# Causal attention inside a fused two-layer block: masks as 32x32 matmuls, one reduction and one exp per pair of score banks, maxima stacked every two units, and stacked queries added by VectorE

**Profiler page.** How to read it: one execution, slowest core, us unless ns; L and a number is a source line. 1 busy time by engine, 2 the same in 40 slices (tenths; PEclk the granted TensorE clock), 3 DMA queues, 4 the chain that set the end, 5 groups by cost and what they waited for, 6 DMA issues and landing times.

```text
span 432.6 us, 7579 instructions
## 1 busy us (share of the span) xinstructions
PE 370.8 (86%) x2866; PEld 229.5 (53%) x2866; DVE 256.8 (59%) x691; ACT 222.4 (51%) x415; POOL 93.7 (22%) x147
## 2 busy tenths in 40 slices
PE   0887966989898998999997989698888799699997
PEld 0644534656566555656575534345556465346637
DVE  2788776486775545622453597546683654778452
ACT  1497553895746776684616341386565324054120
POOL 3300068322824713250110121200000020010000
PEclk9999888999999999999999997799999978899999
DMA  8300000000004000000031000000000000000000
GB/s 292 130 0 2 0 0 2 1 2 2 0 2 144 5 2 0 2 2 2 2 104 62 0 2 0 2 0 2 3 2 3 0 2 0 0 2 0 26 0 24
DMA packets 4786, 8.90 MB, mean 21 GB/s; under 512 B 400, under 2 KB 3600, under 8 KB 4368
## 3 DMA queue, kind: packets, MB, share of 16 engines
q1 hardware_dynamic: 4752, 8.43, 5.6%
HBM read 7.90 MB, written 0.52 MB: 19 GB/s over the span
## 4 chain that ended last, share of the span: by engine, by line
PE 65%; DVE 16%; ACT 10%; issue 3%; POOL 3%; DMA 2%; SPq 0%; ACTq 0%; DVEq 0%
PE ps L513 5%; PE ps L639 5%; PE ps L895 4%; PE ps L488 4%; PE ps L915 4%; PE ps L651 3%; PE ps L897 3%; PE ps L772 3%; PE ps L718 2%; PE ps L557 2%; DMA cx<-in_ctx 2%; ACT regA L1124 2%; PE ps L662 2%; ACT regB L1068 2%; PE ps L476 2%
## 5 line engine op out<-in xcount | busy, mean ns | idle before, releaser
L1068 ACT ACTIVATE regA<-ps,shift,rnk 128x256 f32<-128x256 f32 x80 | 38.3, 576 | 9.4 <-PE ps L639 9.4
L1622 POOL TENSOR_TENSOR rnk<-ssq,half 128x8 f32<-128x8 f32 x24 | 40.6, 1691 | 2.0
L1607 POOL TENSOR_SCALAR rtmp<-mv 128x2 f32<-128x2 f32 x24 | 6.1, 253 | 142.9 <-DVE mv L1200 142.7
L1124 ACT ACTIVATE regA<-ps 128x768 f32<-128x768 f32 (+1 forms) x42 | 26.4, 658 | 15.6 <-PE ps L786 15.4
L1481 DVE TENSOR_REDUCE regA<-ps 128x2 f32<-128x512 f32 (+1 forms) x37 | 22.8, 615 | 17.9 <-PE ps L782 17.8
L946 ACT ACTIVATE regA<-ps 128x256 f32<-128x256 f32 (+2 forms) x44 | 21.2, 502 | 19.2 <-PE ps L810 10.2
L1168 ACT ACTIVATE regA<-ps 128x512 f32<-128x512 f32 x18 | 10.8, 597 | 38.1 <-PE ps L895 38.0
L772 PE MATMUL ps<-regA 128*128 128x256 bf16 x128 | 21.8, 284 | 5.0 <-ACT regA L946 3.0
L1068 ACT ACTIVATE regB<-ps,shift,rnk 128x256 f32<-128x256 f32 x48 | 23.3, 577 | 2.9 <-PE ps L639 2.8
L946 ACT ACTIVATE regB<-ps 128x512 f32<-128x512 f32 (+1 forms) x25 | 11.8, 499 | 18.4 <-PE ps L531 8.9
L895 PE MATMUL ps<-uT,regB 128*128 128x512 f32 x36 | 21.0, 667 | 0.0
(11 more groups left out here) (296 smaller groups left out, 930.1 us busy)
## 6 DMA issues: line engine op xcount, KB each, us to landing
regB<-in_e SPq DMA_DIRECT2D x1, 1736.0 KB, 6.5
w_x<-in_xw SPq DMA_DIRECT2D x1, 1219.0 KB, 11.0
w_k<-in_k SPq DMA_DIRECT2D x1, 1157.0 KB, 6.5
regA<-in_h SPq DMA_DIRECT2D x1, 544.0 KB, 5.9
w_m<-in_m SPq DMA_DIRECT2D x1, 530.0 KB, 7.3
w_f<-in_f SPq DMA_DIRECT2D x1, 514.5 KB, 9.0
x<-in_x SPq DMA_DIRECT2D x1, 512.0 KB, 4.2
cx<-in_ctx SPq DMA_DIRECT2D x1, 512.0 KB, 8.5
```

What stands on the lines that cost most here:

```text
L1068: last = act.activation(pT[n % XH][:, 2 * v + kt, :], scores[:, kt, :], ACT.Exp, bias=shift[:, 1:2], scale=rnk[:, v, 2 * b + kt, n % XH:n ...
L1124: act.activation(pT1[:, (b - 4) % 3, g:g + of.stop - of.start, :], scores[:, :, 0:3 * P], ACT.Exp, scale=1.0 / 11.3125)\
L1622: pool.tensor_tensor(rnk[:, s, tile, :], ssq[:, s, tile, :], half[:, 0:XH], ALU.pow).then_inc(rnk_ready, 1)
```

**Old kernel.**

- time, median of 3 runs: 435.7 us (434.56 to 436.18)
- the profiled execution's own time: 434.37 us
- its span in the profile: 432.6 us
- PE busy: 370.8 us, 86%
- DVE busy: 256.8 us, 59%
- ACT busy: 222.4 us, 51%
- POOL busy: 93.7 us, 22%
- mean granted TensorE clock: 0.957 of 2.4 GHz

**Reference program.**

```python
def _L1_attn_ref(x, qw, kw, vw, ow):
    Q = rope((x @ qw).reshape(batch, seq, n_heads, n_dim), freq)
    K = rope((x @ kw).reshape(batch, seq, n_heads, n_dim), freq)
    V = (x @ vw).reshape(batch, seq, n_heads, n_dim)
    score = Q @ jnp.swapaxes(K, -1, -2) / jnp.sqrt(jnp.float16(dim))
    mask = jnp.tril(jnp.ones((1, 1, seq, seq), dtype=jnp.float32))
    score = score - 10000000000.0 * (1.0 - mask)
    weights = jax.nn.softmax(score, axis=-1)
    attn = weights @ V.astype(jnp.float32)
    merged = jnp.transpose(attn, (0, 2, 1, 3)).reshape(batch, seq, dim)
    return merged @ ow.astype(jnp.float32)
```

**Patch.**

- The causal mask of a score bank was one 128x128 bf16 identity matmul; now it is four of 32x32, on the partitions 32g of the head that the bank belongs to, one for each quarter of the bank's partitions, from a mask of 224 columns with a shifted window.
- The three 128-column blocks of a rows bank are laid out so that one `tensor_reduce` gives three maxima for each of two banks; a small `tensor_tensor` joins two of the three.
- A pair of banks is never split over the ring's end: where it would be, one ring place is passed over and counted as freed with the pair. So each pair is one reduction or one exp.
- Maxima are negated and stacked for two units at a time, not four; "stack" only multiplies the maxima's rows, in a VectorE bank, and VectorE adds the stored `qst[:, 0]`.
- Columns follow rows by three units, not four (`LAG`), and the other steps' places in `AORDER` change. On GpSimd a root comes before some memsets.

```diff
@@ -61,7 +61,7 @@
           ("jmod", 8), ("bd", 128), ("permute", 128)]
 SPEC_R = [("cos", 256), ("sin", 256)]
 SPEC_H = [("ident", 128), ("selq1", 512), ("selq2", 512), ("selk1", 512), ("selk2", 512)]
-SPEC_B = [("ident", 128), ("mask_row", 128), ("mask_col", 128), ("expand", 1024)]
+SPEC_B = [("ident", 128), ("mask_row", 224), ("mask_col", 224), ("expand", 1024)]
 
 
 def width(spec):
@@ -110,11 +110,13 @@
 
         def two_banks(uses, first, second):
 
-            assert uses.number[second] == uses.number[first] + 1
+            assert uses.number[second] == uses.number[first] + 1 and uses.number[first] % 4 < 3
             b = uses.first + uses.number[first] % 4
-            if uses.number[first] % 4 < 3:
-                return [(ps[:, b * 512:(b + 2) * 512].rearrange("p (g n) -> p g n", g=2), slice(0, 2))]
-            return [(pbank(uses, key).unsqueeze(1), slice(k, k + 1)) for k, key in enumerate((first, second))]
+            return ps[:, b * 512:(b + 2) * 512].rearrange("p (g n) -> p g n", g=2)
+
+        def pair_count(uses, first):
+
+            return 3 if ("over", uses.number[first] - 1) in uses.number else 2
 
 
         w_m, w_x, w_f = sb("w_m", [P, width(SPEC_M)]), sb("w_x", [P, width(SPEC_X)]), sb("w_f", [P, width(SPEC_F)])
@@ -231,7 +233,7 @@
         qst = a.f16(2 * 4 * 1024).rearrange("p (v j t) -> p v j t", v=2, j=4)
         kst = a.f16(4 * 1024).rearrange("p (j t) -> p j t", j=4)
         sixteen = a.f32(1)
-        mx = a.f32(B * 2 * 16).rearrange("p (b q j g) -> p b q j g", b=B, q=2, j=4)
+        mx = a.f32(2 * 4 * 4 * 3).rearrange("p (v j g m) -> p v j g m", v=2, j=4, g=4)
         mneg = a.f16(2 * 2 * 4 * 128).rearrange("p (v q j c) -> p v q j c", v=2, q=2, j=4)
         oc1 = a.f32(2 * 256).rearrange("p (v n) -> p v n", v=2)
         or1 = a.f32(2 * 256).rearrange("p (v q n) -> p v q n", v=2, q=2)
@@ -375,27 +377,29 @@
             kind, v = place(s, tile)
             return (hrows[:, v, :], aside[v], late[v])[kind], before[-1] if before else None
 
-        AORDER = [("scores", 0, 0), ("rows4", 1, 0), ("scores", 0, 1), ("scores", 1, 0), ("turn4", 1, 0), ("scores", 1, 1), ("qk", 1, 0)]
-        AORDER += [("scores", 2, 0), ("corr_vo", 0, 0), ("lead", 1, 0), ("scores", 2, 1), ("qk", 1, 1), ("corr_vo", 1, 0), ("scores", 3, 0)]
-        AORDER += [("av", 2, 0), ("lead", 1, 1), ("scores", 3, 1), ("av", 3, 0)]
+        LAG = 3
+        AORDER = [("scores", 0, 0), ("rows4", 1, 0), ("scores", 0, 1), ("turn4", 1, 0), ("scores", 1, 0), ("corr_vo", 0, 0), ("scores", 1, 1)]
+        AORDER += [("scores", 2, 0), ("qk", 1, 0), ("stack", 0, 0), ("scores", 2, 1), ("corr_vo", 1, 0)]
         for n in range(4 * B + 5):
-            b, i = n // 4, n % 4
+            u, b, i = n + LAG, n // 4, n % 4
             if 0 <= n - 2 < 4 * B:
                 AORDER.append(("pv", (n - 2) // 4, (n - 2) % 4))
             if 0 <= n - 3 < 4 * B:
                 AORDER.append(("back", (n - 3) // 4, (n - 3) % 4))
             if n >= 8 and i == 0:
                 AORDER.append(("out", b - 2, 0))
-            if b < B and i == 0:
-                AORDER.append(("stack", b, 0))
-            if b < B:
-                AORDER.append(("scores", n + 4, 0))
-            if n < 2:
-                AORDER.append(("st", 1, n))
+            if u < 4 * B + LAG:
+                AORDER.append(("scores", u, 0))
+            if n < 4:
+                AORDER.append((("lead", 1, 0), ("lead", 1, 1), ("st", 1, 0), ("st", 1, 1))[n])
             if 12 <= n < 16:
                 AORDER.append((("rows5", "queries", "delays", "mix")[n - 12], 0, 0))
-            if b < B:
-                AORDER.append(("scores", n + 4, 1))
+            if u % 2 == 0 and 4 <= u <= 4 * B:
+                AORDER.append(("stack", (u - 2) // 4, (u - 2) % 4 // 2))
+            if u < 4 * B + LAG:
+                AORDER.append(("scores", u, 1))
+            if n < 3:
+                AORDER.append((("qk", 1, 1), ("av", 2, 0), ("av", 3, 0))[n])
             if n >= 4 and i == 3:
                 AORDER.append(("turn", b - 1, 0))
             if 12 <= n < 19:
@@ -416,7 +420,8 @@
 
         def columns_of(n, gp):
 
-            return [(n // 4 - 1, n % 4, g) for g in (2 - 2 * gp, 3 - 2 * gp)] if n >= 4 else []
+            n -= LAG
+            return [(n // 4, n % 4, g) for g in (2 - 2 * gp, 3 - 2 * gp)] if n >= 0 else []
 
 
         da_ready, conv_ready, w_ready, gated, ysq_ready = sem("da_ready"), sem("conv_ready"), sem("w_ready"), sem("gated"), sem("ysq_ready")
@@ -449,6 +454,12 @@
                 if n >= 4:
                     pe.wait_ge(vec_free, n - 3)
                 return pbank(for_vec, key)
+
+            def pair_banks(bank, uses, keys):
+
+                if keys and len(uses.number) % 4 == 3:
+                    uses.add(("over", len(uses.number)))
+                return [bank(key) for key in keys]
 
             def act_has(key):
 
@@ -763,41 +774,40 @@
                         vec_has(("st", 0, 1, b))
                     elif first and b == 8 and i == 0:
                         act_has(("st", 1, 1, 3))
-                    if second and b % 4 == 0 and i == 0:
-                        act_has(("st2", second[0][0], 1))
-                    rows = [vec_bank(("row", *key)) for key in first]
-                    cols = [act_bank(("col", *key)) for key in second]
-                    for banks, at, name in ((rows, P, "mask_row"), (cols, 0, "mask_col")):
-                        for t in banks:
-                            pe.matmul(t[:, at:at + 2 * P].rearrange("p (m k) -> p m k", m=2), KB["ident"],
-                                      KB[name].unsqueeze(1).broadcast_to([P, 2, P]), start=True, stop=False, skip_group_check=True)
+                    if second and second[0][1] % 2 == 0 and i == 0:
+                        vec_has(("st2", second[0][0], second[0][1] // 2))
+                    rows = pair_banks(vec_bank, for_vec, [("row", *key) for key in first])
+                    cols = pair_banks(act_bank, for_act, [("col", *key) for key in second])
+                    for banks, keys, step, name in ((rows, first, 2, "mask_row"), (cols, second, 1, "mask_col")):
+                        for t, (bb, j, g) in zip(banks, keys):
+                            r = slice(32 * g, 32 * g + 32)
+                            for c in range(4):
+                                blocks = t[32 * c:32 * c + 32, 0:(1 + step) * P].rearrange("p (m k) -> p m k", m=1 + step)[:, 0::step, :]
+                                pe.matmul(blocks, KB["ident"][r, r],
+                                          KB[name][r, 96 - 32 * c:224 - 32 * c].unsqueeze(1).broadcast_to([32, 2, P]),
+                                          start=True, stop=False, skip_group_check=True)
                     for t, (bb, j, g) in zip(rows, first):
                         r, at = slice(32 * g, 32 * g + 32), bb * S
-                        pe.matmul(t[:, 0:S], qst[r, 0, j, at + P:at + S], kst[r, j, at:at + S], start=False, stop=True, skip_group_check=True)
+                        pe.matmul(t[:, P:P + S], qst[r, 0, j, at + P:at + S], kst[r, j, at:at + S], start=False, stop=True, skip_group_check=True)
                     for t, (bb, j, g) in zip(cols, second):
                         r, at = slice(32 * g, 32 * g + 32), bb * S
                         pe.matmul(t[:, P:3 * P], kst[r, j, at:at + P], qst[r, 1, j, at:at + S], start=False, stop=True, skip_group_check=True)
                     for t, (bb, j, g) in zip(rows, first):
                         r, at = slice(32 * g, 32 * g + 32), bb * S
-                        pe.matmul(t[:, S:S + P], qst[r, 0, j, at:at + P], kst[r, j, at:at + P], start=False, stop=True,
-                                  skip_group_check=True).then_inc(vec_full, 1)
+                        pe.matmul(t[:, 0:P], qst[r, 0, j, at:at + P], kst[r, j, at:at + P], start=False, stop=True,
+                                  skip_group_check=True).then_inc(vec_full, pair_count(for_vec, ("row", bb, j, g)) - 1 if g % 2 == 0 else 1)
                     for t, (bb, j, g) in zip(cols, second):
                         r, at = slice(32 * g, 32 * g + 32), bb * S
                         pe.matmul(t[:, 0:P], kst[r, j, at + P:at + S], qst[r, 1, j, at + P:at + S], start=False, stop=True,
-                                  skip_group_check=True).then_inc(act_full, 1)
+                                  skip_group_check=True).then_inc(act_full, pair_count(for_act, ("col", bb, j, g)) - 1 if g % 2 == 0 else 1)
                 elif kind == "stack":
 
-                    pe.wait_ge(mneg_ready, b + 1)
-                    for jj in range(2):
-                        t = act_bank(("st2", b, jj)).rearrange("p (j q) -> p j q", j=2)
-                        for j in (2 * jj, 2 * jj + 1):
-                            o = t[:, j % 2, :]
-                            pe.matmul(o, KH["selq1"][:, j * P:(j + 1) * P], qh[:, 0, 0, at:at + S], start=True, stop=False, skip_group_check=True)
```

(53 more changed lines are left out.)

**Predicted.** TensorE was taken to bound the attention's steady stretch, with two waits, at 3.8 us a unit. Saving 3 to 5 us over 16 units and perhaps 2 us in the opening, near 6 us, gave 430 us, range 423 to 439 us.

**Effect.** New time over old: 1.0135, so slower.

The changed kernel takes 442.07 us (median of 4 runs, 439.61 to 443.46), the kernel before 435.94 us on the same chip: ratio 1.0135, 95% interval 1.0088 to 1.0182. It is slower by about 6 us. The profiled execution's span is 441.7 us (432.6 us before), and its mean granted TensorE clock 0.911 of full speed (0.957 before).

What follows compares the result with a forecast made beforehand.

Steps and rivals of the forecast that it cites:

- the forecast's sum: Whole kernel: 3 to 5 us saved over 16 attention units, perhaps 2 us in the opening, near 6 us together.
- The serial wait: Attention, a unit's second score step waits for the first's exp and reduction: step about 1.8 us, unit 3.5 to 3.6 us.
- The small masks overlap as forecast: Attention score step: sixteen 32x32 mask matmuls, if they overlap, bring it from 0.91 us to about 0.6 us.
- the sentence on the other side: Attention, strongest way to slower: issue-bound small masks, about 440 us, or a lower granted clock in the gaps; slower 0.20.
- the stack: Attention: half the stack's matmul columns and ScalarE's copy removed, stack between score steps; about 0.6 us a unit off.
- the opening: Opening, VectorE nearly full: shorter reductions and one score unit fewer gain perhaps 2 us.
- The rival that was named: Attention: small masks bound by issue, step 0.9 us, unit 4.1 us, about 440 us; or lower clock; chance of slower 0.20.

**Why the prediction was wrong.**

The kernel was forecast at 430 us, faster, and measured 442.07 us, slower than the 435.94 us before. The main cause is the rule that a pair of PSUM banks never crosses the end of its ring of four: a place is passed over instead and counted as freed only with the pair behind it, so the second score step of a unit cannot start before VectorE and ScalarE have read the first. Put alone into the kernel before, the rule took it from 435.4 to 450.7 us; taken alone out of the changed kernel, it brought 442.07 down to 429.35 us. The second cause is TensorE's granted clock, which falls to half speed in much of the changed kernel's attention. The first of the two was in the forecast's sum, the second was not.

**The serial wait was seen and priced nearly right.** The prediction said that the first score step of a unit would cost the masks and scores, a 0.95 us reduction and two handovers, about 1.8 us, and a unit (two steps and a `pv`) 3.5 to 3.6 us. Measured at full clock: from the masks at 302.12 us to the next at 303.93 us, 1.81 us, the reduction 955 ns, and a unit of 3.72 us. That is only 0.1 us under the 3.8 us of a unit before, so even at full clock the steady stretch would gain hardly 1.5 us over 16 units where 3 to 5 us were forecast. That explains 2 to 4 us of the 12 us between forecast and measurement, and not the rest.

**The small masks overlap as forecast, and still lose time.** The sixteen 32x32 matmuls of a step take 0.33 us where four 128x128 ones take 0.60 us. "TensorEngine Tiling (Array Packing)", section "Key Properties", of the Trainium skill says that different tiles can load weights and multiply in parallel; the trace agrees: one mask matmul lasts 277 ns on average at full clock (293 to 300 us), and the sixteen of a step together 0.33 us. In the kernel before, the small masks alone measured 436.7 us against 435.7 us, ratio 0.9989 (0.9951 to 1.0027), which is no change clear of the noise, with a clock of 0.933 to 0.949 over the runs against 0.941 to 0.957. With the waits of the passed-over places beside them, they cost 5.6 us: 442.07 us against 436.47 us with wide masks and all else as changed, clock 0.911 to 0.926 against 0.953 to 0.968.

**The step that failed is the one that isn't in the sum: the clock.** All terms were taken at full speed, the saving of the small masks among them (a score step of 0.6 us instead of 0.91 us), and a lower clock was named only in passing, in the sentence on the other side. With the waits in both, and at full clock, a unit takes 4.13 to 4.24 us with wide masks and 3.72 us with small ones: 0.4 to 0.5 us saved, some 7 us over 16 units by estimate. Yet the kernel with small masks is 5.6 us slower, so by estimate the clock cost it 12 to 13 us more than it cost the kernel with wide ones. In the changed kernel TensorE is busy 6.50 of the 10 us from 295 us, where it was 8.61 us before; then the granted clock is 0.52 and 0.63 in the next two stretches of 10 us. A unit takes 4.96 us there instead of 3.72 us. The low level lasts 17 us, from about 305.4 to 322.5 us, with TensorE busy more than 8 us of every 10, so the loss is much larger than the gaps that came before it. It is not the only one: from 265 to 275 us the clock was 0.50 where it was 0.98 before, and from 335 to 345 us 0.56 against 0.95. "TensorE: Matmul & The Clock Gate" of the Trainium skill, section "A second HAM failure mode: psum-queue depth-cycling", describes this pattern in another kernel: matmuls cycle through PSUM banks, TensorE idles briefly between groups, and the clock swings between its two levels. The changed kernel's trace agrees, with waits of 1.19 us for a freed bank ahead of the masks and a clock of 1.00, then 0.52, 0.63 and 0.83. But such waits alone didn't do it here: with wide masks and the same waits the clock of the run was 0.968, and in the kernel before, with places passed over and 17.4 us of idle time ahead of the masks, 0.939 to 0.958 where it is 0.949 to 0.961 without them.

**The waits and the small masks work on each other.** Either alone lowered the clock little or not at all; both together took it to 0.911. And 36 useless 512-column matmuls, 10.2 us of TensorE's work, added to the changed kernel behind its waits cost only 0.9 us (442.93 against 442.07 us), with a clock of 0.938 to 0.957 instead of 0.911 to 0.926. So here work taken from TensorE was worth less than nothing, for the clock took more than it saved. What in the small masks lowers the clock isn't settled: they keep TensorE busy for a shorter time and they are of another shape, and no run changed one alone. Busy time over ten microseconds doesn't account for it by itself: in the kernel before with places passed over, whose masks are wide, TensorE was busy 6.63 of the 10 us from 295 us, nearly as little as the 6.50 us here, and the next ten had a clock of 0.83, not 0.52. Nor did a run put work into the wait itself.

**The rest of the change is worth about what was forecast.** The prediction took 0.6 us a unit off for the stack, 9.6 us over 16 units, and perhaps 2 us off the opening. With pairs split and wide masks, what stays (stack by two units with VectorE's addition, one reduction for a pair, a lag of three, the new order) measured 427.12 us, ratio 0.9796 (0.9730 to 0.9861): 8.5 us faster than before; the parts were not measured one by one. Run by run, from 435.6 us, the rest takes 8.5 us off, passing over adds 9.4 us (427.1 to 436.5 us with wide masks), and small masks add 5.6 us (436.5 to 442.1 us). The order matters: with small masks already there, passing over adds 12.7 us.

**The rival that was named had the right time for a partly wrong reason.** It put about 440 us on small masks bound by issue, a step of 0.9 us and a unit of 4.1 us. Nothing is bound by issue; its other half, a lower clock, is what happened. A chance of 0.20 for slower was too little: a unit forecast at 3.5 to 3.6 us against 3.8 us left little margin for a fall of the clock, and the 3.72 us measured left none.

**What to carry to other kernels.**

A ring of buffers freed by one running count has only as much slack as it has places; to pass over a place so that an operation needn't be split makes six places of a unit out of five, and producer and reader then take turns. It saved 0.15 us of reduction for a pair that would be split (one of 955 ns, against two of 551 ns in the changed kernel with pairs split again) and cost 9 to 15 us: count for each use which read frees the place four before it, before and after. Where a change leaves TensorE standing in gaps of a microsecond, or thins the work between them, price each unit at half clock as well, and treat a saving on TensorE there as unproven until the clock is measured.

**What the runs showed of the hardware.**

The granted clock fell after a stretch in which TensorE was never idle for more than about 1.2 us at a time, only often: from 295 to 305 us of the changed kernel it was busy 6.50 us, and then ran at half clock for about 17 us, though it was busy 8.49 of the ten from 305 us. More TensorE work can be nearly free: 10.2 us of extra matmuls cost 0.9 us. Sixteen 32x32 matmuls of 256 columns took 0.33 us of the chain, four 128x128 ones 0.60 us. And the clock also makes the unchanged opening vary: in the profiled runs, work before the attention ended 1.85 us later in the changed kernel than before, with a granted clock of 0.82 and 0.75 instead of 0.91 and 0.83 between 40 and 80 us, where the code is the same. The changed kernel with wide masks had 0.91 and 0.83 there and the kernel before with small masks 0.81 and 0.76, so it varies from run to run, and 1.85 us of the 9.1 us between the two profiled spans don't come from the change.
